# One product of a fused attention and FFN block moved ahead of a convolution

## The diff under test

The matmuls of y of tile 6 are placed before the first convolution, not behind it. On VectorE, bias and residual of tile 6 are placed before the z work of the first group, and those of tile 7 stand between the z work and the copy of the folded keys. On ScalarE the gelu of tile 6 is placed before the split of z.

```diff
@@ ScalarE
             hi_parts(ffn_raw, ffn_hi, ffn_in, ffn_hi_ok)
+            gelu(NT - 2)
             hi_of_z(0, False)
-            gelu(NT - 2)
             hi_parts(up_raw, up_hi, up_in, up_hi_ok, (0, 1))
             gelu(NT - 1)
@@ VectorE
             lo_of_cond(NT - 1)
 
+            bias_y(NT - 2)
+            residual(NT - 2)
             z_parts(0, False)
+            bias_y(NT - 1)
+            residual(NT - 1)
             dve.wait_ge(keys_mm, 1)
             nc.vector.tensor_copy(folded_keys[:, :, :], ...).then_inc(keys_ok, 1)
-            bias_y(NT - 2)
-            residual(NT - 2)
-            bias_y(NT - 1)
-            residual(NT - 1)
             router(0)
@@ TensorE
             pe.wait_ge(conv_w_ok, 2)
+            y(NT - 2)
             conv(0, False)
-            y(NT - 2)
             y(NT - 1)
```

## What the kernel has to compute

```python
# per batch: a 32x32 mixing matrix, chosen by a small MLP on the condition
c = einsum('boi,bih->boh', agg_w, x) + agg_b[:, :, None]
attn = einsum('ds,td->st', w1, w2) * sparse_mask          # 512 x 512
x = x + gelu(einsum('bds,st->bdt', c, attn) + b2)         # "y", bias, gelu, residual
# grouped convolution with 9 taps, plus a context per batch
z = conv(x, weight, pad=4, groups=4) + ctx[:, :, None] + bias
# 512 x 512 FFN plus 8 low-rank experts, mixed by a router on the mean of z
q = z.mean(axis=1) @ Wq.T
coeffs = softmax(q @ lora_keys.T / sqrt(128))
out = x + z @ W_org.T + sum_e coeffs[e] * (z @ lora_down[e]) @ lora_up[e]
```

## Baseline

| | |
|---|---|
| median of 3 runs | 141.73 us (141.69 to 142.65) |
| the profiled execution's own time, its span | 142.27 us, 140.5 us |
| mean granted TensorE clock | 0.987 of full |
| busy: TensorE matmuls | 131.2 us (93%) |
| busy: VectorE, ScalarE, GpSimd | 95.9 us, 49.7 us, 38.0 us |
| chain that ended last | TensorE 72%, DMA 13%, VectorE 10% |

### Its profile

How to read it: one execution, slowest core, us unless ns; L and a number is a source line. 1 busy time by engine, 2 the same in 40 slices (tenths; PEclk the granted TensorE clock), 3 DMA queues, 4 the chain that set the end, 5 groups by cost and what they waited for, 6 DMA issues and landing times.

```text
span 140.5 us, 2088 instructions
## 1 busy us (share of the span) xinstructions
PE 131.2 (93%) x768; PEld 114.1 (81%) x768; DVE 95.9 (68%) x148; ACT 49.7 (35%) x83; POOL 38.0 (27%) x44
## 2 busy tenths in 40 slices
PE   6999998799998569999999999999999999999992
PEld 5867695488887468899888899898998898999891
DVE  0379979688885997874887777557957757925231
ACT  4555034244444843348930309111135303002000
POOL 3264499989334009315250000000000000000000
PEclk9999999999999986999999999999999999999999
DMA  3999976997999938500050018340040000030013
GB/s 128 353 305 403 351 218 211 387 371 161 214 376 196 300 59 202 85 0 0 5 149 0 0 71 181 52 149 0 0 149 0 0 0 0 3 146 5 0 43 109
DMA packets 24152, 18.90 MB, mean 135 GB/s; under 512 B 17328, under 2 KB 18000, under 8 KB 23632
## 3 DMA queue, kind: packets, MB, share of 16 engines
q1 hardware_dynamic: 23808, 17.21, 40.6%
q0 software_dynamic: 144, 1.05, 2.4%
q10 hardware_dynamic: 192, 0.53, 1.2%
HBM read 14.59 MB, written 4.20 MB: 134 GB/s over the span
## 4 chain that ended last, share of the span: by engine, by line
PE 72%; DMA 13%; DVE 10%; issue 2%; ACT 1%; SPq 0%; DVEq 0%
PE bank L736 14%; PE bank L737 13%; PE bank L738 13%; PE bank L872 6%; PE bank L877 5%; PE bank L873 5%; DMA x_slot<-in_x 5%; DMA agg_rows<-agg 4%; PE bank L757 3%; DMA mix_bias<-agg_rows 3%; DVE bank L559 2%; DMA w_raw<-in_attn_w 2%; PE bank L847 2%; PE bank L852 2%; PE bank L851 2%
## 5 line engine op out<-in xcount | busy, mean ns | idle before, releaser
L872 PE MATMUL bank<-w_hi,down_hi 128*128 128x256 f32 x64 | 16.5, 290 | 0.0
L873 PE MATMUL bank<-w_hi,down_lo 128*128 128x256 f32 x64 | 16.0, 283 | 0.0
L736 PE MATMUL bank<-s_hi,cond_hi_sb 128*128 128x512 f32 x32 | 13.4, 420 | 1.6 <-DVE s_lo L586 1.0
L736 PE MATMUL bank<-ffn_hi,w_hi 128*128 128x512 f32 (+1 forms) x36 | 13.6, 377 | 0.0
L737 PE MATMUL bank<-ffn_lo,w_hi 128*128 128x512 f32 (+1 forms) x36 | 13.2, 368 | 0.0
L737 PE MATMUL bank<-up_lo,w_hi 128*128 128x512 f32 (+1 forms) x36 | 13.2, 367 | 0.0
L736 PE MATMUL bank<-up_hi,w_hi 128*128 128x512 f32 (+1 forms) x36 | 13.2, 367 | 0.0
L738 PE MATMUL bank<-ffn_hi,w_lo 128*128 128x512 f32 (+1 forms) x36 | 13.2, 366 | 0.0
L738 PE MATMUL bank<-up_hi,w_lo 128*128 128x512 f32 (+1 forms) x36 | 13.2, 366 | 0.0
L737 PE MATMUL bank<-s_lo,cond_hi_sb 128*128 128x512 f32 x32 | 12.8, 399 | 0.0
L738 PE MATMUL bank<-s_hi,cond_lo_sb 128*128 128x512 f32 x32 | 12.6, 393 | 0.0
(11 more groups left out here) (127 smaller groups left out, 310.2 us busy)
## 6 DMA issues: line engine op xcount, KB each, us to landing
x_slot<-in_x SPq DMA_DIRECT2D x8, 256.0 KB, 5.1
x<-in_x SPq DMA_DIRECT2D x2, 1024.0 KB, 9.1
spilled<-x SPq DMA_DIRECT2D x8, 256.0 KB, 4.7
main<-spilled SPq DMA_DIRECT2D x8, 256.0 KB, 3.0
out<-x SPq DMA_DIRECT2D x7, 256.0 KB, 2.0
w_raw<-in_attn_w SPq DMA_DIRECT2D x4, 256.0 KB, 4.1
w_raw<-in_attn_w2t SPq DMA_DIRECT2D x4, 256.0 KB, 4.3
mask_sb<-in_mask SPq DMA_DIRECT2D x1, 1024.0 KB, 7.4
```

Of the source, the lines that this page charges most:

```text
L736: pe.matmul(dst, lhs_hi, rhs_hi, start=first, stop=False)
L872: pe.matmul(dst, down_hi[:, q, cols], z_hi_sb[:, q, :], start=q == 0, stop=False)
L873: pe.matmul(dst, down_lo[:, q, cols], z_hi_sb[:, q, :], start=False, stop=False)
```

## A guess before measuring

TensorE was taken to bound the kernel where the change acts; idling eats the early product's gain, and the late copy of the keys leaves a delay of about 1.1 us to the end. Expected 142.9 us, between 141.8 and 144.6.

## On the chip

Run time went up by 1.3%.

| | before | after |
|---|---|---|
| median of 20 runs each | 141.30 us | 142.38 us |
| lowest and highest | 139.51 to 142.65 us | 141.50 to 144.30 us |
| the profiled execution, its span | 142.27 us, 140.5 us | 142.19 us, 140.4 us |
| mean granted TensorE clock of that execution | 0.987 | 0.987 |

The change made the kernel slower: the ratio is 1.0129, with a 95% interval of 1.0096 to 1.0162. That ratio leaves out the slowest executions, eight of before (those above 141.6 us) and two of after; the medians of all 20 differ by 1.08 us, or 0.8%.

A forecast was written before the change was run, and what follows sets the result against it.

The forecast's parts named there:

- The early product fills the pause before the convolution: TensorE before the first convolution: y of tile 6 (2.7 us) fits the 2.66 us gap; keys done some 4 us early.
- The moved epilogue of tile 6 delays the z work: VectorE: transposes start 1.75 us later; TensorE idles from 56.4 to about 59.1 us, low clock likely in h's first half.
- 140.3 us for a kernel without the wait at the keys and without the low clock: Opposite case in h: scores not held by the keys, clock stays up, first column block 1.4 us earlier; 140.3 us.
- The copy of the keys ends near 64.6 us: VectorE, behind tile 7's epilogue: router scores start near 64.65 us instead of 63.62; about 1.1 us delay stays to the end.
- A second fall of the clock: TensorE after the wait at the keys: the clock falls again, which could add up to 1.7 us.

## Review

### Why the prediction was right, and where its sum was off

The main cause of the loss is the copy of the folded keys, which the change puts behind bias, gelu and residual of tile 7 on VectorE. The router scores, which stand in TensorE's stream in the middle of the first h, wait for that copy. With nothing but the copy put back ahead of that epilogue the kernel took 141.34 us in place of 142.38, and was level with the kernel before (ratio 1.0013, interval 0.9968 to 1.0059). That there was no gain left to lose has a second cause: the epilogue of tile 6, moved ahead of the z work, brings the pause and the low clock back ahead of h. With the product of tile 6 moved alone the kernel took 139.81 us.

- **The early product fills the pause before the convolution, and the keys are done some 4 us early.** Right. The wait of 2.66 us is gone, the convolution starts 0.23 us behind a VectorE row that the change cannot move (the bias of cond of tile 7), as against 0.22 before, and the keys start 5.45 us behind that row as against 9.70. With this part of the change alone the kernel took 139.81 us, 1.3% under before. Most of that is the clock: the kernel before with its pause filled by spare matmuls took 140.10 us.
- **The moved epilogue of tile 6 delays the z work, so TensorE idles ahead of h and the low clock returns.** Right: a new pause of 2.50 us, then a granted clock of 0.54 and 0.60 of full in the two stretches of 2 us behind it. But this is not what set the time. With that pause filled by spare matmuls the clock stayed full in the trace, TensorE just waited 2.07 us for the copy of the keys and not 0.71, and the kernel took 142.64 us, no less than with the pause; its six executions with a full clock took 142.2. With the copy ahead as well it took 140.28 us, so the low clock has its price (1.1 to 1.3 us) only when the copy doesn't come later still. The prediction had 140.3 us for a kernel without the wait at the keys and without the low clock, and that is what this kernel took.
- **The copy of the keys ends near 64.6 us and starts the scores some 1.1 us late (64.65 instead of 63.62 us, which is 1.03); the delay stays to the end.** The mechanism was right, the size was not. Against the unmoved row the scores start 0.60 us later than in the trace of before. That row comes 0.67 us earlier in the trace of after, so 0.67 us is added to the times of after to hold them against the forecast. The copy ended at 63.49 us, which makes 64.16 (forecast 64.6); the residual of tile 6 ended at 55.02 (55.15), the transposes started at 56.25 (56.5), and the router's sum ended at 62.1 (62.4). Adding up whole durations made the chain 0.4 us too long, mostly because an instruction of VectorE can start a little before the one ahead of it has ended: the residual of tile 7 ends at 63.40 us by its row, and the copy behind it starts at 63.31. From the scores to the end nothing of the delay was won back: the span behind the unmoved row is 0.57 us longer.
- **The median moved by 1.08 us all the same, close to the 1.1 us that was forecast, because of a term that the sum left out.** The trace of before shows an execution in which the clock fell behind the pause, and the sum took that as given. In 8 of 19 executions on one chip it did not fall, and those took 140.2 us at the median, as against 141.74 for the other eleven. With the pause of the kernel before filled, all ten executions had a full clock and took 140.10 us. After the change all 20 executions show a mean clock of 0.988 or less; why not one of them escaped is open. Against the executions of before with the low clock the loss is 0.64 us, as the traces say; against the others it is about 2.2 us.
- **A second fall of the clock could add up to 1.7 us.** Four of the 20 executions after show a mean clock of 0.976 and not 0.988, and took 142.3 to 143.3 us. With the pause ahead of h filled, four of ten executions still show 0.988, and they took about 1.5 us more than the six with a full clock (143.7 against 142.2 us at the median): a fall that this pause cannot have brought. That it stands behind the wait at the keys was not seen in a trace, and a kernel without that wait, the one before, shows 0.976 in one of 19 too.

The forecast loss of 1.1 us was thus met (1.08) partly by luck: a term that was 0.5 us too large stood beside one of about 0.5 us that was missing. The forecast time of 142.9 us shows the first of these alone: it stood on three executions of before that took 141.73 us at the median, and came out 0.5 us too long. Whether the loss is over 1%, to which the prediction gave 0.42, or within 1%, to which it gave 0.50, depends on which executions count: the ratio is 1.3%, the medians differ by 0.8%, and against the executions of before with the low clock it is 0.5%.

### What to carry to other kernels

When work is moved ahead on one in-order engine, look at every small instruction that now stands behind it and ask which other engine waits for it: here a copy of 0.18 us, put behind 2 us of work that could wait, turned a change that was otherwise level with before into a loss of 1.0 us. Move the producer that fills a pause without its consumers, unless a wait asks for them: the product alone took 139.81 us, the product with its epilogue 142.38. When a trace shows a low clock behind a short pause, take more than one execution of the kernel before as the base.

### What the runs showed of the hardware

The fall of TensorE's clock behind the same pause of about 2.7 us differs between executions of one and the same kernel: 1.0 in some, 0.988 in others, with about 1.5 us between them (140.2 and 141.74 us at the median). The Trainium skill, "TensorE: Matmul & The Clock Gate", in the section "What's actually happening", says that the moment at which the clock changes differs from run to run, because the gate does not start in step with the kernel. The traces agree: behind pauses of 2.5 to 2.7 us the granted clock fell to 1.2 GHz at 51.4 us in the kernel before, 1.1 us behind the pause's end; at 58.2 us in the changed kernel, right at its end; and at 60.1 us with the copy of the keys put back ahead, 1.6 us behind it.

A VectorE subtraction with both inputs in SBUF was held by GpSimd's subtractions. It takes 0.69 us alone. In the kernel with y of tile 6 moved alone one started at 56.15 us and took 1.56 us; GpSimd ended at 57.15, so it ended 0.56 us later. In the trace of before one started at 71.53, took 1.08 and ended 0.55 us behind GpSimd's 72.06. The rows, of the one trace and then of the other:

```profile
56.15 1.56 DVE L645 TENSOR_TENSOR w_lo<-mask_sb,w_hi 128x512 fp32r<-128x512 f32 x1 [0.69 <-ACT w_hi L449]
...
71.53 1.08 DVE L681 TENSOR_TENSOR w_lo<-mask_sb,w_hi 128x512 fp32r<-128x512 f32 x1
```

The Trainium skill, "SBUF — State Buffer", section "Who interferes with whom", says that a VectorE instruction with two SBUF inputs contends with a GpSimd instruction that reads SBUF. The traces agree. By the rows it held the scores for about 0.87 us in the kernel with y of tile 6 moved alone, and let TensorE wait 0.86 us for the low part of h. That is about the 1.6 us by which that kernel, expected at 138.2 us, missed its forecast: work that came earlier on VectorE met GpSimd work that it had missed or met for less time before. No run took the GpSimd work away.
